# A Mamba2 mixer with written-out steps and another ScalarE order, and a feed-forward part whose down projection runs group by group into four PSUM banks

## The diff under test

The mixer's loop is written out. ScalarE takes the squares of a block's first chunk in the step before, those of the others earlier, and waits for the out-projection of one tile; `gate_in` of tile 10 and two silu stand elsewhere; VectorE has `x_dt(s + 1, ..., 0, 0)` ahead of the split of y. In the feed-forward part the down units go group by group over the four tiles into four banks, four half groups behind the fills of the same block; the fill ring has four banks, and the transposes take turns in it.

```diff
-        with eng.Fori(0, (NB - 4) // 2) as r:
-            step(2 * r, 0, True, True, True)
-            step(2 * r + 1, 1, True, True, True)
-        for s in range(NB - 4, NB):
+        for s in range(NB):
             step(s, s % 2, s < NB - 1, s < NB - 2, s < NB - 3)
...
         def squares(s, par, c):
             act.wait_ge(s_y, 1 + s * NC + c + 1)
-            act.wait_ge(s_op, 1 + s * NT)
-            act.wait_ge(s_yl[0], 1 + 2 * s)
-            act.wait_ge(s_yl[1], 1 + 2 * s)
+            act.wait_ge(s_op, 1 + max((s - 1) * NT + c // 2 + 1, 0))
...
+            squares(s, par, 1)
+            if proj:
                 conv_in(s + 1, 0)
             state(s, 2)
             if proj:
                 conv_in(s + 1, 2)
-            squares(s, par, 0)
+            squares(s, par, 2)
             if proj:
                 conv_in(s + 1, 3)
                 softplus_log(s + 1)
-            squares(s, par, 1)
-            if proj:
                 conv_in(s + 1, 4)
+                act.wait_ge(s_yl[0], 1 + 2 * s)
+                act.wait_ge(s_yl[1], 1 + 2 * s)
+                gate_in(s + 1, other, 10 - NCONV)
                 silu(s + 1, other, 0)
-            squares(s, par, 2)
-            if proj:
+                conv_in(s + 1, 5)
                 state(s, 3)
-                gate_in(s + 1, other, 10 - NCONV)
                 silu(s + 1, other, 2)
-                silu(s + 1, other, 3)
-                conv_in(s + 1, 5)
                 conv_in(s + 1, 6)
             squares(s, par, 3)
             if proj:
+                silu(s + 1, other, 3)
...
                 state(s + 1, 0)
+                squares(s + 1, other, 0)
                 skip(s + 1, other, 1)
...
-QB = 5
+QB = 4
+DOWN_LAG = 4
+DOWN_UNITS = [0, 0, 3, 3, 3, 3]
...
+def ring_use(G, j):
+    i, g = G // GT, G % GT
+    turned = min(i, NBF - 1) * NTF + (min(max(g - 6, 0), NTF) if i + 1 < NBF else 0)
+    return 8 * G + turned + j
...
+def down_units(slot):
+    i, r = max(slot - DOWN_LAG, 0) // (2 * GT), max(slot - DOWN_LAG, 0) % (2 * GT)
+    done = lambda n: sum(DOWN_UNITS[:n]) + 2 * max(n - len(DOWN_UNITS), 0)
+    return [(i, u) for u in range(done(r), done(r + 1))] if slot >= DOWN_LAG and i < NBF else []
...
             if i > 0:
-                pe.wait_ge(s_tl, i * NTF + t)
-            bank = pT if i > 0 else pT0[t]
+                use = ring_use((i - 1) * GT + 6 + t, 8)
+                bank_free(use)
+                bank = pQ[use % QB]
...
-        def down(i, u, out):
-            t, g = u // GT, u % GT
+        def down(i, u):
+            g, t = u // NTF, u % NTF
...
             if g == 0:
-                reached(pe, s_q, 2 * (i * NTF + t - 1))
+                reached(pe, s_q, 2 * ((i - 1) * NTF + t + 1))
...
+            for G in range(NG):
+                i, g = G // GT, G % GT
+                if g == 0:
+                    pe.wait_ge(s_tl, (i + 1) * NTF)
+                for gu in range(2):
+                    for k in range(KD):
+                        fill(G, gu, k)
+                    for block, u in down_units(2 * G + gu):
+                        down(block, u)
+                if i + 1 < NBF and 6 <= g < 6 + NTF:
+                    transposes(i + 1, g - 6)
+            for slot in range(2 * NG, 2 * NG + DOWN_LAG):
+                for block, u in down_units(slot):
+                    down(block, u)
...
-                if i > 0 and g in (3, 6, 9):
-                    squares(i - 1, g // 3 - 1, pD[(g // 3 - 1) % 2])
-                    down_out(i - 1, g // 3 - 1, pD[(g // 3 - 1) % 2])
+                if i > 0 and g in (1, 2):
+                    for t in range(2 * g - 2, 2 * g):
+                        squares(i - 1, t, pD[t])
+                        down_out(i - 1, t, pD[t])
...
-            if i > 1:
-                block_out(i - 2, g, slot)
+            if i > 0:
+                block_out(i - 1, g, slot)
...
-DOWN_AT = [[], [], [0], [1], [2], [3], [4], [5], [6], [7, 8], [9, 10]]
+DOWN_AT = [[], [0], [1], [2], [3], [4], [5], [6], [7], [8], [9, 10]]
```

More of the change, by code:

```diff
@@ L253, in mixer, with steps @@
                 s_x1out, s_ch)
-    def steps(eng, step):
-        with eng.Fori(0, (NB - 4) // 2) as r:
-            step(2 * r, 0, True, True, True)
-            step(2 * r + 1, 1, True, True, True)
-        for s in range(NB - 4, NB):
+    def steps(step):
+        for s in range(NB):
             step(s, s % 2, s < NB - 1, s < NB - 2, s < NB - 3)
@@ L263, in load_x @@
         def load_x(b):
-            sp.dma_start(xin[:], d["u"][bass.ds(b * T, T), :].rearrange("(t p) d -> p t d", p=P)).then_inc(s_xin, 16)
+            sp.dma_start(xin[:], d["u"][b * T:(b + 1) * T, :].rearrange("(t p) d -> p t d", p=P)).then_inc(s_xin, 16)
         def seg_rhs(b, par):
@@ L307, in step @@
             sp.wait_ge(s_x1out, 1 + s * 16)
-            sp.dma_start(x1[:], d["u"][bass.ds(s * T, T), :].rearrange("(t p) d -> p t d", p=P)).then_inc(s_xres, 16)
+            sp.dma_start(x1[:], d["u"][s * T:(s + 1) * T, :].rearrange("(t p) d -> p t d", p=P)).then_inc(s_xres, 16)
             if proj:
@@ L322, in step @@
             sp.wait_ge(s_x1[1], 1 + s + 1)
-            sp.dma_start(d["x1"][bass.ds(s * T, T), :].rearrange("(t p) d -> p t d", p=P), x1[:]).then_inc(s_x1out, 16)
+            sp.dma_start(d["x1"][s * T:(s + 1) * T, :].rearrange("(t p) d -> p t d", p=P), x1[:]).then_inc(s_x1out, 16)
         head(0)
-        steps(sp, step)
+        steps(step)
         sp.wait_ge(s_x1out, 1 + 16 * NB)
@@ L525, in tensor @@
         exponents(0, 0, 3)
-        steps(pe, step)
+        steps(step)
     def scalar(act, head):
@@ L558, in silu @@
             if m == 0:
-                act.wait_ge(s_mc, 1 + max(b - 1, 0) * NC if isinstance(b, int) else 1 + b * NC - NC)
+                act.wait_ge(s_mc, 1 + max(b - 1, 0) * NC)
                 act.wait_ge(s_gp, 1 + b)
@@ L751, in scalar @@
         state(0, 1)
+        squares(0, 0, 0)
         skip(0, 0, 1)
         decays(0, 3, first=True)
-        steps(act, step)
+        steps(step)
     def gpsimd(pool, head):
@@ L819, in gpsimd @@
         pool.wait_ge(s_rest, 48)
-        steps(pool, step)
+        steps(step)
     def vector(dve, head):
@@ L982, in step @@
                 one_plus(s + 1)
-            else:
-                head(1)
             mix(s, par, 3)
@@ L990, in step @@
                 convs(s + 1, [2, 3])
-            else:
-                head(2)
             add_skip(s, par, 3)
             gated(s, par, 3)
+            if not proj:
+                head(1)
+                head(2)
             if proj:
@@ L1018, in step @@
             y_norm(par, 0)
+            if proj:
+                x_dt(s + 1, 1 - par, 0, 0)
             for half in range(2):
@@ L1023, in step @@
                                   ALU.subtract).then_inc(s_yl[0], 1)
-            if proj:
-                x_dt(s + 1, 1 - par, 0, 0)
             y_norm(par, 1)
@@ L1169, in vector @@
         third(0, 0)
-        steps(dve, step)
+        steps(step)
     ends = {"x1_ready": (s_x1[1], 1 + NB), "x1_stored": (s_x1out, 1 + 16 * NB)}
@@ L1181, with banks_released @@
 NNEWTON = 12
+def banks_released():
+    freed = []
+    for G in range(NBF * GT):
+        i, g = G // GT, G % GT
+        for f in range(8 * G, 8 * G + 8):
+            freed.append(("odd" if f % 2 else "even", f // 2 + 1))
+        if i + 1 < NBF and 6 <= g < 6 + NTF:
+            freed.append(("low", (i + 1) * NTF + g - 6 + 1))
+    return freed
+def ring_use(G, j):
[6 more added lines that the diff above has]
+    return [(i, u) for u in range(done(r), done(r + 1))] if slot >= DOWN_LAG and i < NBF else []
 def gate_up_pairs(q):
@@ L1242, in ffn @@
     last = sb("f_last_rms", [P, 2, NTF])
[L1243 to L1248, removed]
+    pD = [bank("f_pD0"), bank("f_pD1")]
+    pQ = [bank("f_pQ0"), bank("f_pQ1"), bank("f_pQ2")]
+    pD = pD + [bank("f_pD2")]
+    pQ = pQ + [bank("f_pQ3")]
+    pD = pD + [bank("f_pD3")]
+    pT0 = [pQ[2], pQ[0], pQ[1], pQ[3]]
+    released = banks_released()
     NG = NBF * GT
@@ L1323, in tensor, with bank_free @@
     def tensor(pe):
+        def bank_free(use):
+            if use >= QB:
+                kind, count = released[use - QB]
+                pe.wait_ge({"even": s_eva, "odd": s_evd, "low": s_tl}[kind], count)
         def transposes(i, t):
             pe.wait_ge(s_xn, i * NTF + t + 1)
+            bank = pT0[t]
             if i > 0:
-                pe.wait_ge(s_tl, i * NTF + t)
-            bank = pT if i > 0 else pT0[t]
+                use = ring_use((i - 1) * GT + 6 + t, 8)
+                bank_free(use)
+                bank = pQ[use % QB]
             for k in range(KD):
@@ L1331, in transposes, with fill @@
             ins.then_inc(s_tp, 1)
[L1333 to L1336, removed]
+        def fill(G, gu, k):
+            i, g = G // GT, G % GT
+            use = ring_use(G, 4 * gu + k)
+            bank_free(use)
             w = wv[:, k, g * GC + gu * P:g * GC + gu * P + P]
```

(40 more changed lines are left out.)

## The computation

```python
x = L0_attn_u                                        # [1, 2048, 512] fp32
x = x + mixer(_layernorm(x))                         # Mamba2
x = x + ffn(_layernorm(x))
# mixer: in-projection to z, xBC, dt; 4-tap convolution and silu of xBC; softplus of dt;
#        chunked scan (chunks of 64 tokens, 16 heads of 64, state 64); + x * D; * silu(z);
#        y * rsqrt(mean(y * y) + EPS) * norm_w; y @ W_out.T
# ffn, weights dequantized from 4 bits with a scale for each 128 inputs (I = 1408):
gate_up = jnp.einsum('bsh,oh->bso', x, w_gu)
gate, up = (gate_up[..., :I], gate_up[..., I:])
h = jax.nn.silu(gate) * up
y = jnp.einsum('bsi,hi->bsh', h, w_down)
rms = jnp.sqrt(jnp.mean(y * y, axis=-1, keepdims=True) + EPS)
return y / rms
```

## The kernel as it stood

| | us |
|---|---|
| median of 3 runs | 869.38 (864.43 to 873.19) |
| profiled execution | 873.03 |
| its span in the profile | 871.2 |
| TensorE busy | 725.8 (83%) |
| VectorE busy | 684.9 (79%) |
| ScalarE busy | 536.4 (62%) |
| GpSimd busy | 291.8 (33%) |
| first fill of feed-forward block 0 | starts at 549.3 |
| first fill of block 1, first down unit | start at 631.9, 634.3 |
| last first-half fill matmul of the last block | starts at 835.4 |

### Its profile

One profiled execution on the slowest core, in us unless ns is written; L12 is line 12 of the kernel. 1 busy time (PEld: TensorE's weight loads), 2 busy tenths in 40 slices (PEclk: granted clock), 3 DMA queues, 4 the chain that ended last, 5 costly groups with the idle time before them and its releaser, 6 DMA issues.

```text
span 871.2 us, 14499 instructions
## 1 busy us (share of the span) xinstructions
PE 725.8 (83%) x4951; PEld 425.9 (49%) x4972; DVE 684.9 (79%) x1272; ACT 536.4 (62%) x1065; POOL 291.8 (33%) x285
## 2 busy tenths in 40 slices
PE   0257879989889899899898967666699999999997
PEld 0146656665565566655655634222234544444443
DVE  5486787978879979889789799799887677876661
ACT  4575566757756776777567642455666676676651
POOL 6001031111201310212013122266776656566640
PEclk9988789989999999999999996878999999999999
DMA  8102310110120201101102132300000000010011
GB/s 341 53 3 59 82 27 26 50 27 25 52 51 26 51 26 50 27 26 50 27 25 51 50 116 81 121 0 1 0 1 1 2 0 1 1 50 1 0 72 74
DMA packets 16430, 37.57 MB, mean 43 GB/s; under 512 B 3616, under 2 KB 3808, under 8 KB 15328
## 3 DMA queue, kind: packets, MB, share of 16 engines
q1 hardware_dynamic: 16352, 36.59, 14.4%
HBM read 27.41 MB, written 9.18 MB: 42 GB/s over the span
## 4 chain that ended last, share of the span: by engine, by line
PE 43%; issue 27%; DVE 16%; ACT 7%; POOL 6%; POOLq 0%; DVEq 0%; ACTq 0%; DMA 0%
PE f_pQ L1338 7%; PE f_pQ L1339 7%; POOL late L771 4%; PE f_pD L1351 4%; PE f_pD L1352 4%; PE pA L331 4%; PE pA L333 4%; PE pA L332 4%; PE f_pD L1350 3%; PE pY L402 1%; DVE wf L1516 1%; DVE f_parts_b L1524 1%; DVE acc L883 1%; DVE xs L931 1%; POOL late L782 1%
## 5 line engine op out<-in xcount | busy, mean ns | idle before, releaser
L331 PE MATMUL pA<-m_xt_h,early_w_in_h 128*128 128x259 f16 x576 | 167.6, 291 | 49.5 <-DVE early_w_in_l L1089 23.6
L333 PE MATMUL pA<-m_xt_h,early_w_in_l 128*128 128x259 f16 x576 | 166.1, 288 | 0.0
L332 PE MATMUL pA<-m_xt_l,early_w_in_h 128*128 128x259 f16 x576 | 166.0, 288 | 0.0
L1457 POOL TENSOR_TENSOR f_parts_a<-f_parts_a,f_parts_b 128x512 f32<-128x512 f32 x88 | 114.6, 1303 | 117.6 <-DVE f_parts_b L1524 117.6
L771 POOL TENSOR_TENSOR late<-late 128x256 f32<-128x256 f32 (+2 forms) x96 | 58.0, 604 | 210.2 <-ACT late L622 204.9
L883 DVE SCALAR_TENSOR_TENSOR acc<-raw,conv_w,acc 128x256 f32<-128x256 f32 x216 | 105.7, 524 | 21.1 <-ACT raw L553 18.6
L1524 DVE SCALAR_TENSOR_TENSOR f_parts_a<-f_pQ,early_gsc,f_parts_a 128x512 f32<-128x512 f32 x88 | 65.8, 748 | 50.6 <-ACT f_parts_a L1384 40.8
L1384 ACT ACTIVATE f_parts_a<-f_pQ,early_gsc 128x512 f32<-128x512 f32 x88 | 60.4, 686 | 73.0 <-PE f_pQ L1339 72.4
L331 PEld LDWEIGHTS pA<-m_xt_h,early_w_in_h 128*128 128x128 f16 x576 | 59.9, 104 | 79.8 <-DVE early_w_in_l L1089 24.0
L1338 PE MATMUL f_pQ<-early_w_in_l,early_word 128*128 128x512 f16 x176 | 72.6, 412 | 30.1 <-DVE f_parts_b L1524 13.7
L551 ACT ACTIVATE acc<-pA,conv_b,conv_w 128x256 f32<-128x256 f32 x72 | 40.3, 559 | 53.6 <-PE pA L333 53.5
(11 more groups left out here) (214 smaller groups left out, 1589.8 us busy)
## 6 DMA issues: line engine op xcount, KB each, us to landing
late<-in_w_in SPq DMA_DIRECT2D x4, 1152.0 KB, 13.5
early_reused<-in_u SPq DMA_DIRECT2D x8, 512.0 KB, 3.4
seg_r<-seg_scratch SPq DMA_DIRECT2D x16, 256.0 KB, 5.2
late<-in_u SPq DMA_DIRECT2D x8, 512.0 KB, 3.5
x_scratch<-late SPq DMA_DIRECT2D x8, 512.0 KB, 2.8
out<-f_o SPq DMA_DIRECT2D x3, 1024.0 KB, 4.4
decay<-in_w_out SPq DMA_DIRECT2D x1, 2048.0 KB, 8.1
early_w_in_h<-x_scratch SPq DMA_DIRECT2D x2, 1024.0 KB, 7.8
```

Source lines behind the costliest of these rows:

```text
L331: nc.tensor.matmul(out, a_h, b_h, start=start, stop=False)
L332: nc.tensor.matmul(out, a_h, b_l, start=False, stop=False)
L333: return nc.tensor.matmul(out, a_l, b_h, start=False, stop=stop)
L1457: pool.tensor_tensor(a, a, part_b[:, gu, G % 2, :], ALU.add).then_inc(s_c, 1)
```

## Timing with the edit

Run time went up by 1.4%.

| | before | after |
|---|---|---|
| median | 867.63 us (864.43 to 873.19, 4 runs) | 880.13 us (877.15 to 882.32, 4 runs) |
| profiled execution, its span | 873.03, 871.2 us | 877.15, 875.4 us |
| first fill of the feed-forward part starts at | 549.3 us | 542.0 us |
| the four blocks, to the last fill | 286.3 us | 316.8 us |
| last fill to the end | 35.6 us | 16.5 us |

The ratio of the times is 1.0142 with a 95% interval of 1.0100 to 1.0183: the changed kernel is slower by 12.5 us. The last three lines of the table are read from the timeline of the two traces. The tail behind the last fill got 19.1 us shorter, which was the aim of the new down order, and the blocks ahead of it got 30.5 us longer.

The account below looks back on a forecast made before the run. TensorE was taken to bound the mixer and feed-forward blocks 1 to 3, VectorE block 0. Mixer, tail, transposes and borders summed as 869.4 - 5 - 20 + 8 + 3 = 855 us, range 834 to 874.

Parts of the forecast that it names:

- mixer: Mixer: ScalarE's new order feeds GpSimd earlier, 0.7 us off each of seven steps, about 5 us; written-out loop not priced.
- tail behind the last fill: Last block's end: down units move into block 0's room, 8 units stay behind, exposed chain costs about 3 us: 20 us gained.
- feed-forward block 0: Feed-forward block 0: VectorE is the limit (18.3 of 20 us busy), TensorE has room for down units; no cost entered.
- three borders: Three block borders: ScalarE's four squares and copies, crowded into two groups, cost 1 us at each border.
- The transposes in the ring: Blocks 1 and 2: fourth fill after each of eight transposes waits for ScalarE and VectorE, 1 us each, 8 us.
- The prediction's case for the other side: Block 0: four banks leave VectorE dry 1.5 us in about 18 half groups, 27 us, giving 882 us; slower by over 1%: 0.15.
- A ring of four instead of five: Feed-forward fills: the ring of four was charged only the 8 us of transpose waits in blocks 1 and 2.

## Review

### Why the prediction was wrong

The forecast was 855 us, 1.6% faster; it came out 1.4% slower, at 880 us. The main cause is that the transposes of the next block's input take turns in the ring of four fill banks. Each holds its bank for 3.3 to 4.3 us, until VectorE has taken the low part out of it, and the fourth fill behind it waits 1.4 to 2.3 us in blocks 1 and 2, where TensorE is the limit. With the transposes moved ahead of two down units and VectorE's split moved up, and nothing left out, the kernel took 863.9 us instead of 880.1; with the transposes put into a ring of four in the kernel before, it took 894.7 us, against 875.4 us with the ring of four and a bank of their own.

Point by point, with the trace of the kernel that has the new mixer and the old feed-forward part as the base, so that the mixer cancels:

| term | forecast | measured |
|---|---|---|
| mixer | -5 us | -1.2 us by the medians, -2.8 us by the ratio (-5.6 to +0.1), from the run with it alone |
| tail behind the last fill | -20 us | -19.1 us (35.6 to 16.5) |
| feed-forward block 0 | 0 | +7.8 us (84.6 to 92.4) |
| blocks 1 and 2 | +8 us, and +3 us for the three borders | +12.1 and +9.9 us |
| block 3, to its last fill | in the borders | +1.8 us |

The last four lines add up to +12.6 us before rounding; the medians with the same mixer differ by 14.0 us (866.1 and 880.1). The forecast also started from 869.4 us, where the median of all runs of the kernel before is 867.6.

- **The tail** was right, in mechanism and size. 24 matmuls stay behind the last fill and the chain from the last fill to the output is in the open.
- **The transposes in the ring** were seen and mis-sized. The step that failed is "I estimate 1 us each for the eight transposes in blocks 1 and 2: 8 us". The eight waits were 13.0 us, and the four in block 0, put at nothing, another 7.2 us. The estimate counted an even and an odd fill of 0.69 and 0.75 us ahead of VectorE's split. In six of the eight groups that path was right, and the wait was 1.4 us. In the first transpose group of each block it was 2.3 us, since VectorE was behind when the transposes ended: an odd fill of the group before, a normalisation of 0.54 us and a step of the Newton iteration for a reciprocal root stood ahead as well, and that step took 1.22 us where it takes 0.15 alone. So a wait's length depends on where the last reader's queue stands, and not on the readers' durations alone. With the transposes moved ahead of two down units and the split moved up, the stretch from the first to the last fill took 16.9 us less, 2.6 of them in block 0.
- **Block 0** was taken to be VectorE's, with room for TensorE. Before the change that was so: TensorE waited 27.1 us there for VectorE to free banks. With down units in the block TensorE has other waits: it waits for the transposes' banks (7.2 us) and for the down weights' low part from GpSimd (4.4 us), and in that time issues no fills; VectorE's waits for a fill or for ScalarE behind it grew from 8.0 to 18.0 us. With the transposes moved ahead of two down units, block 0 still takes 89.8 us, against 84.6, and the wait for the down weights grows to 7.6 us. The prediction's case for the other side (VectorE dry for 27 us in block 0, 882 us in all) came near the time by luck: block 0 lost 7.8 us, and blocks 1 and 2 lost 22.0.
- **A ring of four instead of five** was priced only through the transposes. Alone in the kernel before, it costs 8.1 us by the medians and 6 us by the ratio (3 to 10 by the interval). How much of that it costs under the new order of the down units wasn't measured.
- **The borders** came out larger than 1 us each: groups 0 to 4 of blocks 1, 2 and 3 take 33.9, 32.7 and 32.0 us, against 29.2, 30.2 and 30.2. Together that is 8.9 us, of which 1.9 us is a wait for the last down weights at the start of block 1. In groups 1 and 2 ScalarE does two squares and two copies (0.6 us each) behind its fills. Group 2 has no down units at all, and there ScalarE is busy for 5.6 of 5.7 us and TensorE for 4.3 (728.0 to 733.7 us). So ScalarE's crowding costs time just where TensorE has nothing else to do. That is read from the trace alone; no run isolates it.
- **The mixer** gave less than was forecast. The order was meant to feed GpSimd's sums earlier, but TensorE's wait for them grew from 2.0 to 3.7 us a step, while the waits for a projection bank shrank from 2.1 to 0.6 us. From one block's store to the next the new order takes 57.9 us in nearly every step. In the trace of before it was 59.9, 59.4 and 58.3 us as long as the loop took part, and 56.6, 58.3 and 57.9 us in the written-out steps. But of the 7.3 us by which its first fill comes later than the changed kernel's, 5.5 us are there at the first block's store, and that store starts between 156.9 and 161.4 us in three traces of the old mixer and between 155.7 and 158.2 us in three of the new one. Where the new mixer's small gain lies, if there is one, stays open; the loop written out by itself wasn't run.

### What to carry to other kernels

When a short-lived result is put into a ring whose other users turn over fast, the ring moves at the pace of that result's last reader: look up where that reader's instruction stands in its queue at that moment, and add up what stands ahead of it. If it must share the ring, give the producer work that needs no bank right behind it, and let the last reader come before anything that waits for the next group. An order that gets rid of a serial tail pays only if the waits that it brings into the blocks ahead cost less than the tail: here 19 us were saved at the end and 31 us lost ahead of it.

### What the runs showed of the hardware

One operation of a Newton step of VectorE on 128x4 fp32 values (both inputs in SBUF) took 1.22 us at 682.36 us and ended at 683.58; GpSimd's addition of two 128x512 tensors in SBUF ran from 682.07 to 683.57. Such a step is three operations (L1573, L1575, L1577), and the changed kernel's trace has 45 of them from 640 us on. The 31 that began beside an idle GpSimd took 0.15 to 0.16 us each. The 14 that began beside a busy one took 0.31 to 1.23 us, and each ended 0.02 us after GpSimd's instruction. The odd fills, which read one input from PSUM, took 0.75 us on average both beside an idle GpSimd (57 of them) and beside a busy one (73).

The Trainium skill, "SBUF — State Buffer", section "SBUF: two separate sides", says that VectorE and GpSimd share one pair of ports, an exclusive lock held for a whole instruction, which a VectorE operation with two SBUF inputs needs too against a GpSimd operation that reads SBUF. By that rule the small step waits for GpSimd's end, and the trace agrees: the two ends lie 0.02 us apart. So a chain of tiny VectorE operations beside a busy GpSimd isn't cheap. Here such an operation stood ahead of the reader that TensorE was waiting for; that group waited 2.25 us, where the next one, whose operations ran free, waited 1.43 us. How much of the difference is the operation's is not isolated, since a normalisation of 0.54 us stood in the longer queue as well.
